# Scores of the next step ahead of the values on TensorE, and the low part of some probabilities on GpSimd

## The edit

On TensorE the scores of step s + 1 are issued at the end of the feed-forward work of step s, ahead of the values, the sums of squares and the projections of step s; until now they were the first work of step s + 1. In the 15 steps of the stage `PROB` that hold no feed-forward unit, GpSimd takes the low part of the probabilities in place of VectorE, with a semaphore of its own (`g_pl`), and those who wait for the low part wait for the semaphore of the engine that takes it.

```diff
--- before.py
+++ after.py
@@ -222,7 +222,7 @@
         d_sqm = {s: sem(f"d_sqm_{s}") for s in "AC"}
         d_q, d_k, d_v = sem("d_q"), sem("d_k"), sem("d_v")
         d_mx = sem("d_mx")
-        d_pl = sem("d_pl")
+        d_pl, g_pl = sem("d_pl"), sem("g_pl")
         d_ol = sem("d_ol")
         d_osum, d_rinv = sem("d_osum"), sem("d_rinv")
         d_on = sem("d_on")
@@ -288,6 +288,18 @@
                 if ffn_at(t)[0] and ffn_at(t)[2] > 0:
                     return ffn_at(t)
             return None, None, None
+
+        def low_by_pool(n):
+
+
+            return ffn_at(n + PROB)[0] is None
+
+        def low_taken(eng, n):
+
+            if n < 0:
+                return
+            by_pool = low_by_pool(n)
+            eng.wait_ge(g_pl if by_pool else d_pl, sum(low_by_pool(m) == by_pool for m in range(n + 1)))
 
         SPLITS = (("A", SPLIT_A), ("B", SPLIT_B), ("C", SPLIT_C))
 
@@ -399,7 +411,7 @@
                     first = first_half(b)
                     transpose(pt[:, g % 2, 0, first:2, :, :].rearrange("p a b c -> p (a b) c"),
                               prob[:, g % 2, 0, first:2, :, :].rearrange("p a b c -> p (a b c)"), t_ph[g % 2])
-                    sp.wait_ge(d_pl, 8 * b + g + 1)
+                    low_taken(sp, 8 * b + g)
                     transpose(pt[:, g % 2, 1, first:2, :, :].rearrange("p a b c -> p (a b) c"),
                               prob[:, g % 2, 1, first:2, :, :].rearrange("p a b c -> p (a b c)"), t_pl[g % 2])
                 b = block_at(step, SPLIT_B)
@@ -484,6 +496,12 @@
                 b = block_at(step, ADD_C)
                 if b is not None:
                     power(rms_inv["C"], sq_mean["C"], d_sqm["C"], g_rms["C"], b)
+                b, g = group_at(step, PROB)
+                if b is not None and low_by_pool(8 * b + g):
+                    need(pool, t_pl[g % 2], 16 * (4 * b + g // 2))
+                    low(prob_part(prob[:, g % 2, 1, :, :, :], b), prob_f32(b, g),
+                        prob_part(prob[:, g % 2, 0, :, :, :], b), a_ph, 8 * b + g + 1, g_pl)
+
 
                 s, bf, c = ffn_at(step - 1)
                 if s and c > 0:
@@ -763,7 +781,7 @@
                                          op0=ALU.mult, op1=ALU.mult).then_inc(d_h[s], 1)
 
             def masked_max(b, g):
-                need(dve, d_pl, 8 * b + g - 1)
+                low_taken(dve, 8 * b + g - 2)
                 need(dve, d_bias, 8 * (b - 1) + g + 1)
                 first = 0 if b % BPS else P
                 for o in range(2):
@@ -847,7 +865,7 @@
                     take_scaled_lo(v[:, b % BPS, :, DK:2 * DK], head_view(ps_m[:, :]), v[:, b % BPS, :, 0:DK],
                                    a_v, b + 1, d_v, 2.0 ** -V_LOG2)
                 b, g = group_at(step, PROB)
-                if b is not None:
+                if b is not None and not low_by_pool(8 * b + g):
                     need(dve, t_pl[g % 2], 16 * (4 * b + g // 2))
                     take_lo(prob_part(prob[:, g % 2, 1, :, :, :], b), prob_f32(b, g),
                             prob_part(prob[:, g % 2, 0, :, :, :], b), a_ph, 8 * b + g + 1, d_pl)
@@ -1000,17 +1018,6 @@
 
             def step_of(step):
 
-                b, g = group_at(step, SCORES)
-                if b is not None:
-                    if step == SCORES:
-                        pe.wait_ge(a_lo, 8)
-                    need(pe, d_mx, 2 * groups_by(step - 1, SCORES))
-                    if g == 0:
-                        pe.wait_ge(t_q, 16 * (b + 1))
-                        pe.wait_ge(t_k, 16 * (b + 1))
-                    scores(b, g)
-
-
                 s, b, c = ffn_at(step)
                 sb_, bb, cb = ffn_before(step)
                 first = s == "A" and b == 0
@@ -1034,6 +1041,17 @@
                     if c == 0:
                         need(pe, d_x1 if s == "A" else d_x3, b)
                     down(s, b, c, step)
+
+
+                b, g = group_at(step + 1, SCORES)
+                if b is not None:
+                    if step + 1 == SCORES:
+                        pe.wait_ge(a_lo, 8)
+                    need(pe, d_mx, 2 * groups_by(step, SCORES))
+                    if g == 0:
+                        pe.wait_ge(t_q, 16 * (b + 1))
+                        pe.wait_ge(t_k, 16 * (b + 1))
+                    scores(b, g)
 
 
                 b, g = group_at(step, PV)
```

## The computation

```python
x = x + 0.5 * ffn(layernorm(x), w_gate_up, w_proj)
x = x + attn(layernorm(x), Wq, Wk, Wv, Wo)
x = x + 0.5 * ffn(layernorm(x), w_gate_up, w_proj)

def ffn(x):                       # hidden size 2048, ternary weights in groups of 64
    gate, up = split(x @ ternary(w_gate_up).T)
    h = silu(gate) * up
    return (h * rsqrt(mean(h * h) + eps)) @ ternary(w_proj).T

def attn(x):                      # 32 heads of 16, blocks of 128 rows, window 128
    scores = q @ k_window.T / 4   # keys: the block before and the own block
    probs = softmax(where(valid, scores, lowest))
    return (probs @ v_window) @ Wo.T
```

## Where the time went without the edit

| | before |
|---|---|
| time, median of 3 | 2160.08 us (2159.56 to 2160.76) |
| the profiled execution's own time | 2157.68 us |
| its span | 2155.9 us |
| TensorE matmul busy | 1957.3 us (91%) |
| VectorE busy | 1691.1 us (78%) |
| ScalarE busy | 1391.6 us (65%) |
| GpSimd busy | 803.5 us (37%) |
| TensorE busy from 1000 to 1400 us | 391.97 us of 400, clock 1.00 |
| TensorE busy from 200 to 400 us | 178.07 us of 200, clock 0.94 |
| TensorE busy from 1960 to 2156 us | 153.16 us of 196, clock 0.90 |

### Profiler output for the unedited kernel

The page is one execution under the profiler, slowest core; times in us unless marked ns, Lnnn a source line. Parts: engine busy times, 40 slices in busy tenths (PEclk is TensorE's granted clock), DMA queues, the critical chain, the costliest instruction groups (busy, mean ns, idle before and its releaser), DMA issues. The chain is left out here.

```text
span 2155.9 us, 61838 instructions
## 1 busy us (share of the span) xinstructions
PE 1957.3 (91%) x24960; PEld 1435.5 (67%) x24960; DVE 1691.1 (78%) x4411; ACT 1391.6 (65%) x2341; POOL 803.5 (37%) x689
## 2 busy tenths in 40 slices
PE   2448799999999999999999999999999999999777
PEld 1426477777777777776777777776777777777455
DVE  8965688878887888878887888878887888878773
ACT  7735666666666666666666676666666666666562
POOL 0022343434444443434344444334344444433222
PEclk9668899999999999999999999999999999999889
DMA  4223565657665565656656675546666576546651
GB/s 167 86 89 55 99 114 110 110 87 119 103 105 104 95 122 110 107 92 114 109 100 104 94 124 110 106 92 115 106 103 102 94 124 112 106 84 114 113 100 20
DMA packets 759837, 222.15 MB, mean 103 GB/s; under 512 B 744704, under 2 KB 744704, under 8 KB 759040
## 3 DMA queue, kind: packets, MB, share of 16 engines
q1 hardware_dynamic: 759552, 218.20, 56.1%
HBM read 25.17 MB, written 8.39 MB: 16 GB/s over the span
## 5 line engine op out<-in xcount | busy, mean ns | idle before, releaser
L618 ACT ACTIVATE masked<-masked,exp_bias,exp_scale 128x256 f32<-128x256 f32 (+1 forms) x1024 | 502.2, 562 | 56.0 <-DVE exp_bias L834 54.3
L773 DVE CUSTOM_DVE_ANT_0 masked<-ps_s,mask 128x256 f32<-128x256 f32 (+1 forms) x1024 | 338.2, 386 | 191.6 <-PE ps_s L953 190.7
L521 ACT ACTIVATE h_hi<-hid 128x512 f16<-128x512 f32 x256 | 160.8, 628 | 263.0 <-DVE hid L762 251.5
L492 POOL TENSOR_TENSOR acc_A<-acc_A,sq 128x512 f32<-128x512 f32 x96 | 126.8, 1321 | 456.8 <-ACT sq L635 449.7
L747 DVE TENSOR_TENSOR h_lo<-hid,h_hi 128x512 f16<-128x512 f32 x256 | 198.2, 774 | 112.7 <-ACT h_hi L521 109.9
L747 DVE TENSOR_TENSOR prob<-masked,prob 128x1024 f16<-128x1024 f32 (+1 forms) x256 | 281.8, 1101 | 5.7 <-ACT prob L641 5.5
L492 POOL TENSOR_TENSOR acc_C<-acc_C,sq 128x512 f32<-128x512 f32 x96 | 122.5, 1276 | 383.2 <-ACT sq L635 383.2
L525 ACT ACTIVATE hid<-ps_g 128x512 f32<-128x512 f32 x256 | 151.2, 591 | 173.2 <-PE ps_g L919 173.1
L919 PE MATMUL ps_g<-xt_C,wgu_t 128*128 128x128 f16 x4096 | 253.9, 221 | 9.2 <-DMA xt_C<-xh 9.2
L919 PE MATMUL ps_g<-xt_A,wgu_t 128*128 128x128 f16 x4096 | 257.8, 222 | 0.5 <-DMA xt_A<-xh 0.5
L919 PEld LDWEIGHTS ps_g<-xt_C,wgu_t 128*128 128x128 bf16 x4096 | 232.3, 99 | 32.4 <-issue 19.4
(11 more groups left out here) (150 smaller groups left out, 3189.8 us busy)
## 6 DMA issues: line engine op xcount, KB each, us to landing
stream<-in_L_attn_x_dram SPq DMA_DIRECT2D x32, 256.0 KB, 3.1
pt<-prob SPq DMA_TRANSPOSE x512, 3.2
out_dram<-stream SPq DMA_DIRECT2D x32, 256.0 KB, 2.6
stream<-in_L_ffn_w_gate_up_dram SPq DMA_DIRECT2D x4, 1024.0 KB, 5.7
prob<-in_L_ffn_w_gate_up_dram SPq DMA_DIRECT2D x4, 1024.0 KB, 5.7
stream<-in_L_ffn_w_proj_dram SPq DMA_DIRECT2D x2, 1024.0 KB, 4.8
prob<-in_L_ffn_w_proj_dram SPq DMA_DIRECT2D x2, 1024.0 KB, 4.7
stream<-in_L_attn_Wq_dram SPq DMA_DIRECT2D x1, 1024.0 KB, 5.6
```

Of the source, the lines that this page charges most:

```text
L492: pool.tensor_tensor(out=acc[s][:, :], in0=acc[s][:, :], in1=sq[:, (step - 1) % 2, :], op=ALU.add).then_inc(g_acc[s], 1)
L521: act.activation(dst, src, ACT.Copy, scale=scale).then_inc(done, 1)
L618: t = act.activation(p, p, ACT.Exp, bias=exp_bias[:, 4 * g + h:4 * g + h + 1], scale=exp_scale[:, 0:1])
L773: m = dve.tensor_tensor_reduce(masked[:, g % 2, 2 * pair + o, first:2 * P], ps_s[:, o * CH + pair * 2 * P + first:o * CH + (pair + 1) * 2 ...
```

## Forecast, written ahead of the run

Where the change acts, TensorE was taken to bound the kernel, short of work only in front of the values. 2160 - 24 (middle) - 10 (start and the steps without FFN units) = 2126 us, range 2112 to 2144.

## On the chip

Change in run time: -1.6%.

| | before | after |
|---|---|---|
| time | 2159.82 us (median of 4) | 2123.59 us (median of 4, 2123.13 to 2124.6) |
| ratio | | 0.9835, 95% interval 0.9818 to 0.9852 |
| span of the profiled execution | 2155.9 us | 2121.3 us |
| VectorE busy | 1691.1 us | 1713.0 us |
| GpSimd busy | 803.5 us | 831.1 us |

The change makes the kernel 36.2 us faster. The sums of squares on TensorE (rows `ps_o<-ones,acc_C` and `ps_o<-ones,acc_A`) cut both traces at the same places of the program: the first one of stage C and the last one of stage A enclose the middle, 220 steps (27.5 blocks) which all hold a feed-forward unit.

What follows compares the result with a forecast made beforehand.

Steps and rivals of the forecast that it cites:

- What bounds the middle: Where the change acts, TensorE bounds the kernel and is short of work only in front of the values.
- VectorE's lag as the cause of the waits: Most blocks: VectorE idles 2.51 us for scores after V's projection, so two steps later the values wait, about 1.2 us each.
- The term of the middle: In most blocks the earlier scores remove nearly all of the values' 1.2 us wait for o_norm: 22 to 25 us.
- That V's projection makes the lag: After V's projection VectorE would start some 2.5 us earlier; about 1 us of it reaches o_norm two steps later.
- The term of the start and the end: There lie 27 us and most of 15.4 us of the values' waits; a quarter is saved, about 10 us.
- the loop: In steps without FFN units the loop scores, maxima, low part, o_norm, values is broken open; part of the 10 us.
- The second step that failed: In steps without FFN units VectorE loses 1.2 us of work per step; part of the 10 us.
- The way to the other side: Scores wait for maxima and K's transpose ahead of ready values; half the steps lose 0.2 us, about 2180 us; slower 0.03.

## Review

### Why the prediction was right, and which of its terms were off

**The outcome.** 2126 us was forecast and 2123.59 us measured, 36.2 us under the time before (ratio 0.9835, 0.9818 to 0.9852). The main cause is the order on TensorE: with the scores moved and the low part left on VectorE in every step the kernel took 2122.61 us. With GpSimd's share and the old order it took 2166.46 us, 6 us more than the kernel before.

**The parts of the run.** The sums of squares on TensorE cut the run: the middle goes from the first one of stage C to the last one of stage A, 220 steps that all hold a feed-forward unit; the start and the end are what lies before and behind it. Eight steps make a block. The time of a step or block is the mean over 26 blocks of the middle, from one gate projection to the next.

**What bounds the middle: right.** The prediction held that TensorE is short of work only in front of the values. In the middle of the run TensorE's idle time fell from 28.2 us to 1.4 us, and the stretch from 1665.8 to 1636.2 us.

**VectorE's lag as the cause of the waits: right.** VectorE used to sit idle until the scores came, which TensorE issued behind a projection. The waits of VectorE in the middle before, and then three of its waits in the kernel after:

```profile
DVE masked L773 <- PE ps_s L953: 156.9, 98, 2.6
```

```profile
DVE k L769 <- ACT k L539: 58.9, 28, 2.5
...
DVE q L769 <- ACT q L539: 18.5, 16, 2.3
...
DVE v L769 <- ACT v L539: 9.8, 14, 0.9
```

Before, 156.9 us passed in front of the maxima. Now no wait of VectorE for the scores is listed in the middle: the maxima are done while TensorE projects. These three waits come behind them and sum to 87.2 us. What VectorE gains there it hands on. With the scores put ahead of the projections but behind the values, the middle took 1638.4 us. So of the 28.7 us that the full move saves there with the low part on VectorE (1665.8 less 1637.1), 27.4 us need no more than getting past the projection.

**The term of the middle: one wait sized right, another missing.** Forecast were 22 to 25 us, from the wait of the values for `o_norm` in most blocks, relieved by the lead that V's projection gives. Measured: 29.6 us. A block's mean time fell by 1.06 us, and the step that held the wait (the third behind V's projection) fell from 7.01 to 6.12 us, that is 0.89 us. Over 27.5 blocks this one step gives 24.5 us, which is the forecast. The rest, which the prediction did not have, is mostly in the step of V's projection itself, 8.79 to 8.63 us. There the values no longer wait for the transposed probabilities. All six listed waits of this kind in the middle before stood there, such as this one of the timeline:

```profile
1381.15 0.55 PE L976 MATMUL ps_o<-v,pt 128*128 128x33 f16 x16 [0.63 <-DMA pt<-prob]
...
1381.56 0.38 PE L942 MATMUL ps_m<-wv_hi,xt_B 128*128 128x512 f16 x1
```

With the scores ahead of V's projection alone that step stayed at 8.78 us and those waits at 3.1 us; with them ahead of all projections it was 8.64 us and the waits were gone. So it is the lead from an earlier projection, most likely K's, the nearest one; K's alone was not run.

**That V's projection makes the lag: only partly right.** The forecast put the whole lag down to the wait behind V's projection. With the scores ahead of V's projection alone the kernel took 2139.35 us and the middle 1649.9 us. That is 15.9 us of gain, and the step with the wait fell from 7.01 to 6.43 us. The leads from the other projections bring most of the rest: a block took 59.84 us with V's alone and 59.45 us with the scores ahead of all four, behind the values in both; the difference is mainly 0.14 us in the step of V's projection and 0.12 us in that of Q's. The place ahead of the values takes the step with the wait from 6.38 to 6.12 us, but other steps give most of it back, so that the block only falls to 59.36 us.

**A listed wait is less than what it costs.** The waits that vanished from the middle are 25.4 us (26.5 less 1.1), the time is 29.6 us; the busy time of the same matmuls fell by 2.8 us as well. One such step, just behind the middle, had a listed wait of 1.12 us and lasted 7.40 us before, and without a wait 6.13 us after: 1.27 us apart. The end of a matmul that nothing follows may be what is missing. Four matmuls in a row take 1.03 us in the timeline and one alone 0.38 us, so one starts 0.22 us behind the other and 0.16 us of each lies under the next. In front of a wait that is laid bare. Times 27 waits this is an estimate of 4.3 us, about what lies between the two sums.

**The term of the start and the end: too large, and two steps of it wrong.** Forecast were 10 us: a quarter of the values' waits there, because the loop from the scores over the maxima and `o_norm` to the values would be broken open and VectorE relieved of work. Measured were 5.4 us at the start and a loss of 0.4 us at the end.

The first step that failed is the loop. TensorE's waits at the start (total us, times, longest us), before and after:

```profile
PE ps_o L976 <- DVE o_norm L788: 10.6, 4, 6.7
PE ps_o L976 <- DMA pt<-prob: 5.3, 3, 3.4
...
PE ps_s L953 <- DVE row_max L773: 1.7, 2, 1.0
```

```profile
PE ps_s L971 <- DVE row_max L791: 11.7, 6, 3.2
...
PE ps_o L994 <- DVE o_norm L806: 2.9, 2, 2.6
...
PE ps_o L994 <- DMA pt<-prob: 1.3, 1, 1.3
```

The values' waits fell by 11.7 us, but the scores, now issued earlier, waited 10.0 us more for the maxima of the scores before them. At the end before:

```profile
PE ps_o L976 <- DVE o_norm L788: 18.9, 6, 6.0
...
PE ps_o L976 <- DMA pt<-prob: 6.1, 3, 4.0
...
PE ps_s L953 <- DVE row_max L773: 0.4, 1, 0.4
```

There the values' waits fell from 25.0 to 17.1 us and those of the scores, for the maxima and for K's transpose, rose from 0.4 to 6.0 us. So much of the wait only moved from the values to the scores. With the low part left on VectorE the same waits at the end went to 13.8 and 8.4 us.

The second step that failed is that taking 1.2 us of work off VectorE would be a gain at the end. With the low part left on VectorE the end took 157.1 us, 6.1 us less than before; GpSimd's share took all of that back. At the start its share goes with 2.9 us less under the new order (321.5 against 324.4 us) and with 1.0 us more under the old one (327.9 against 326.9 us), in one profiled execution of each. Timeline at the end, after:

```profile
1980.91 2.12 POOL L472 TENSOR_TENSOR prob<-masked,prob 128x1024 f16<-128x1024 f32 x1 [5.04 <-ACT prob L659]
...
1980.97 0.42 DVE L791 CUSTOM_DVE_ANT_0 masked<-ps_s,mask 128x256 f32<-128x256 f32 x1
...
1981.43 1.62 DVE L852 TENSOR_SCALAR exp_bias<-row_max,neg_exp_scale,prob_bias 128x4 f32<-128x4 f32 x1
...
1983.09 2.08 ACT L636 ACTIVATE masked<-masked,exp_bias,exp_scale 128x256 f32<-128x256 f32 x4 [2.32 <-DVE exp_bias L852]
...
1983.58 0.81 DVE L806 TENSOR_TENSOR o_norm<-o_sum,row_inv 128x128 f32<-128x128 f32 x1
...
1984.55 0.61 PE L994 MATMUL ps_o<-v,pt 128*128 128x33 f16 x16 [2.70 <-DVE o_norm L806]
```

and the same place with the low part on VectorE:

```profile
1985.24 0.56 DVE L852 TENSOR_SCALAR exp_bias<-row_max,neg_exp_scale,prob_bias 128x4 f32<-128x4 f32 x1
...
1985.71 1.21 DVE L765 TENSOR_TENSOR prob<-masked,prob 128x1024 f16<-128x1024 f32 x1
1985.83 2.08 ACT L636 ACTIVATE masked<-masked,exp_bias,exp_scale 128x256 f32<-128x256 f32 x4 [1.26 <-DVE exp_bias L852]
...
1987.90 0.55 PE L994 MATMUL ps_o<-v,pt 128*128 128x33 f16 x16 [2.25 <-DVE o_norm L806]
```

GpSimd needs 2.12 us for what takes VectorE 1.21 us. While it runs, VectorE's four-column `exp_bias` stands for 1.62 us and ends with it, at 1983.05 and 1983.03 us. ScalarE's exponentials wait 2.32 us in place of 1.26 us, and the 1.2 us taken off VectorE are lost again in `exp_bias` (1.06 us longer) and `o_norm` (0.81 us in place of 0.29 us). All 15 `exp_bias` of the end, after and with the low part on VectorE (busy us, mean ns):

```profile
L852 DVE TENSOR_SCALAR exp_bias<-row_max,neg_exp_scale,prob_bias 128x4 f32<-128x4 f32 x15 | 12.1, 803 | 0.6
```

```profile
L852 DVE TENSOR_SCALAR exp_bias<-row_max,neg_exp_scale,prob_bias 128x4 f32<-128x4 f32 x15 | 6.5, 436 | 0.6
```

The later transposes show in TensorE's waits of the end (total us, times, longest us), after and with the low part on VectorE:

```profile
PE ps_o L994 <- DMA pt<-prob: 11.1, 3, 4.9
...
PE ps_o L994 <- DVE o_norm L806: 6.0, 3, 2.7
PE ps_s L971 <- DVE row_max L791: 4.1, 3, 2.2
...
PE ps_s L971 <- DMA kt<-k: 1.9, 1, 1.9
```

```profile
PE ps_o L994 <- DVE o_norm L806: 10.8, 4, 4.2
...
PE ps_s L971 <- DVE row_max L791: 5.5, 4, 2.7
PE ps_o L994 <- DMA pt<-prob: 3.0, 2, 1.5
PE ps_s L971 <- DMA kt<-k: 2.9, 1, 2.9
```

The waits for the transposed probabilities grew by 8.1 us and those for `o_norm` shrank by 4.8 us. But waits are the smaller part of the 6.5 us that the end is longer. TensorE's idle time there is 40.8 us against 39.1 us with the low part on VectorE, and its busy time 122.8 us against 118.0 us, at a mean granted clock of 0.86 against 0.88; the traces lack some matmul records (1501 against 1489 are there), so the split is rough. One step holds half of the loss: from the values at 1984.55 us to the next ones it takes 6.94 us, and 3.63 us with the low part on VectorE, since Q's projection runs there at half the clock and the sum of squares waits 0.58 us for GpSimd. What starts this, the slower subtraction, the blocked VectorE or both, was not separated.

**The way to the other side: it came outside the middle.** It was that the scores, now ahead of the values, would hold these up by waiting for the step's maxima or for K's transpose. No such wait is in the middle. At the start and the end together these waits rose from 2.1 to 17.7 us, which the forecast had kept out of its sum. The price put on it was also added up wrongly: half of 256 steps at 0.2 us are 25.6 us, and 2160 and 25.6 are 2186 us, not about 2180.

The errors of the two terms went in opposite directions (5.6 us too little, 5 us too much), so it is partly luck that the sum came so close.

### What to carry to other kernels

In a loop that is full on one engine, look for what the second engine waits for at the start of its step. If it is a short product queued behind long work that it doesn't depend on, issue it ahead of that work: here 0.39 us of scores put ahead of 2.6 us of projection gave 27 of 29 us in the middle, although TensorE itself had no wait there: VectorE had. Where the first engine is not full, look at whether the product issued earlier has to wait itself: at the start and the end 15.6 us of such waits came in. Put the gain down by step of the period, since one lead may relieve waits several steps later and in more than one step. Before work is moved from VectorE to GpSimd, look at what small VectorE instructions run beside it, and run the two halves of a combined change apart: here one half alone cost 6 us with the old order.

### What the runs showed of the hardware

- A GpSimd instruction holds up some VectorE instructions until it ends, and not others. Beside the subtraction at 1980.91 us the row maxima, which read `ps_s` from PSUM, kept their 0.42 us, while `exp_bias` (128x4, all in SBUF) took 1.62 us and ended within 0.02 us of it. `o_norm`, beside the GpSimd addition that followed (`acc_C`, 1982.99 to 1984.25 us), took 0.81 us and ended 0.14 us behind that; with the low part on VectorE it took 0.29 us at this place. The Trainium skill's page "SBUF — State Buffer", section "SBUF: two separate sides", describes a port pair shared by VectorE and GpSimd as "an **exclusive lock**, not a bandwidth split", for which a VectorE operation competes if it has two inputs in SBUF or runs in a two-port mode. The trace agrees for `o_norm`, which has two inputs in SBUF and was held up, and for the maxima, which have one and were not; `exp_bias` has a single tensor input, and no row shows whether it ran in such a mode.
- VectorE that runs earlier meets GpSimd elsewhere. With the order alone its 256 subtractions for the low part averaged 1209 ns in place of 1101 ns, 309.5 us in place of 281.8 us, for the same instructions. Of the 192 wide ones (128x1024) 107 started while a GpSimd instruction ran, against 67 before, and averaged 1435 ns against 1226 ns; none of the others took more than 1226 ns in either kernel. In the middle, where TensorE stayed full, no wait of TensorE came of it.
- The granted clock made the loss at the end larger. With GpSimd's share it was 1.00 (2.4 GHz) up to 1984 us, fell to 0.50 (1.2 GHz) while TensorE still waited its 2.70 us in front of the values, and was back at 1.00 by 1991 us; nearly all matmuls of Q's projection in between stood at 0.63 us. With the low part on VectorE, where this wait was 2.25 us, the clock was 1.00 in the same part of the program and they stood at 0.38 us. What decides between the two was not tried.
